# ScalarE divides the probabilities of steps with two equal parts, and one copy of the query latents is issued an iteration earlier

## The chip, the cores and the metric

The kernel runs on one core of a Trainium2 chip. That core has five engines, each with its own queue of instructions, which are tied together by semaphores alone: TensorE (PE; its weight loads, PEld, are listed apart), VectorE (DVE), ScalarE (ACT), GpSimd (POOL) and SyncE (SP), which here only issues DMAs. The metric is device time in microseconds (us), less is better. Three runs of the kernel before gave 1670.16, 1671.16 and 1671.36 us, so the median is 1671.16 us.

## The reference, cut to what matters

The input x is 8 batches of 512 tokens with 128 channels, all in float32. Three layers follow each other: half a feed-forward layer, attention, half a feed-forward layer again.

```python
x = x + 0.5 * ffn(layernorm(x))
x = x + attention(layernorm(x))          # 16 heads
x = x + 0.5 * ffn(layernorm(x))

# attention: one set of queries, three sets of keys and values, mixed by a gate per batch
nq = rms(x @ w_cq) * g_q                 # query latents, 96 wide
a1 = attn(q, k1, v1, causal=True)        # keys from a latent of 32
a2 = attn(q, ks, vs, causal=False)       # keys of the 32 tokens with the highest score
a3 = attn(q, kw, vw, causal=True)        # a second set of keys of all tokens
out = gate[0] * a1 + gate[1] * a2 + gate[2] * a3
```

`attn` is softmax(q k / sqrt(96)) v. The two causal ones are most of the work: for each batch, head and block of 128 queries a row of scores is computed up to the diagonal, the row's maximum is subtracted, the exponential is taken and summed, and the row is divided by its sum.

## The kernel before

A head group of four heads in one batch is an *iteration*: 8 batches by 4 groups make 32 of them. An iteration has 20 *steps*, n = 0 to 19, ten for `a1` and ten for `a3`. A step holds one or two blocks of score rows, at most 512 columns in all. The pattern repeats every five steps: blocks of 128 and 384 columns; one of 512; **two of 256** (the same block of queries for two heads); one of 512; 128 and 384. The steps with two equal parts are thus n = 2, 7, 12 and 17.

A step n passes through the engines in this order:

- PE computes the scores into one of three banks and adds the mask (`score_step`).
- DVE takes the negated row maximum (`max_step`), ACT the exponential with its row sum (`exp_step`), and DVE the reciprocal of the sum (`invert_step`).
- POOL multiplies the exponentials in `probs` by that reciprocal (`normalise_step`), one instruction for a block.
- Four steps behind the scores, PE transposes the divided probabilities into one of two other banks (`transpose_step`, L609), and a step later ACT (even steps) or DVE (odd steps) moves them to `probs_t` (`move_step`).
- At slot 16 and at slot 6 of the next iteration PE multiplies them with the values (`weighted_values`, L620).

Every engine's program is written out by hand as one sequence of *slots*: slot n holds what the engine does while PE computes the scores of step n. In slot n PE does the extra work of that slot, the scores of n and the transposes of n - 4; ACT the move of n - 5 where that is even, the extra work and the exponential of n; DVE the move of n - 5 where that is odd, the extra work, the maximum of n and the reciprocal of n - 1; POOL the division of n - 1 and, in slots 2, 3, 12 and 13, a rotation of keys or queries (L933, L935). The extra work of the slots projects the next iteration's queries and keys, treats the chosen 32 tokens (`a2`; its exponential is L870 on ACT in slot 9, its sum L1266 on DVE in slot 10) and prepares the next batch (layer norm, feed-forward, latents, choice of tokens). All of this waits on semaphores that count steps.

The middle seven batches are a hardware loop: its body holds four iterations and starts at slot 11 of an iteration (`CUT = 11`). Slots 0 to 10 of the very first iteration stand ahead of the loop, and the last batch's four iterations behind it, written out with constant counts. In the loop, the counts that semaphores are compared with are computed by register instructions.

SP issues the loads and the copies that spread projected heads over partitions. For each iteration, `mid` does the queries and first keys of the next one and `head` the second keys of the current one. In a batch's fourth iteration `head` also issues the copy of the next batch's query latents, from `m_nq` to `nqb` (`load_nqb`, L352 to L354), between the first four and the other eight copies of `kwh`. PE first reads it in slot 9 of that iteration (L510, L681).

Of the kernel before, what the change touches and what calls it, by code (L numbers as in the profile page):

```python
# [9 lines left out]
ACT = mybir.ActivationFunctionType  # L10
AX = mybir.AxisListType

B, T, C = 8, 512, 128
# [6 lines left out]
G = H // HG  # L20
# [6 lines left out]
P_RING, T_RING = 5, 2  # L27
# [16 lines left out]
NS = len(STEPS)  # L44
# [12 lines left out]
def parts(n):  # L57
    at = 0
    for a, h, qt in STEPS[n]:
        yield a, h, qt, at, (qt + 1) * 128  # L60
        at += (qt + 1) * 128
# [5 lines left out]

def moved_by(n):
    return n // 2 + 1


PAIR = 20 * 128
# [46 lines left out]
def macaron_kernel(nc, x, wr_t, wk_t, wv_t, mu_r, mu_k, w_lat, w_gate, w_imp, g_q, g_kv,  # L119
                   wc, wq, wl, wp, ident_c, mask_c, block_c, iota_c, cosk_c, sink_c,  # L120
                   coskr_c, sinkr_c, out):
    with ExitStack() as ctx:
# [3 lines left out]
        def sem(name):  # L126
            return ctx.enter_context(nc.semaphore(name))
# [30 lines left out]
        def twice(rows, width):  # L158
# [68 lines left out]
        probs = sb("probs", [128, P_RING * T])  # L227
        lsum = sb("lsum", [128, 2 * NS])
        linv = sb("linv", [128, 2 * NS])
# [27 lines left out]
            sem(n) for n in ("s_s2t", "s_m2", "s_d2", "s_p2", "s_l2", "s_p2t"))  # L257
        s_s, s_mx, s_exp, s_t = sem("s_s"), sem("s_mx"), sem("s_exp"), sem("s_t")
        s_ev = {True: sem("s_ev_vector"), False: sem("s_ev_scalar")}
        s_o, s_linv, s_norm, s_acc, s_linv2, s_n2 = (  # L260
            sem(n) for n in ("s_o", "s_linv", "s_norm", "s_acc", "s_linv2", "s_n2"))
        s_x2 = sem("s_x2")
        s_store = sem("s_store")

# [57 lines left out]
        def _(sp):  # L322
# [20 lines left out]
            def load_wcs(g):  # L343
                sp.dma_start(wcs_s[:], wc[g][:, 0:512]).then_inc(s_wcs, 16)
# [7 lines left out]
            def load_nqb(made):  # L352
                sp.wait_ge(M["nq"], made + 1)
                sp.dma_start(nqb[:], m_nq[:]).then_inc(s_nqb, 16)  # L354
# [63 lines left out]
            def mid(now):  # L418
                new = now.made is not None and now.g == G - 1
                next_heads(now.it + 1, (now.g + 1) % 2, now.it * NS + NS // 2, now.made if new else None)  # L420
                end = now.made is None and now.g == G - 2
                if not end:
                    load_wq((now.g + 2) % G)
                sp.wait_ge(*unit_done(now, "s2t"))
                chosen_heads(now.it + 1)
                if not end:
                    load_wcs((now.g + 2) % G)

            def head(now):
                if not now.first:  # L430
                    sp.wait_ge(s_s, now.it * NS)
                sp.wait_ge(s_kwn, now.it + 1)
                spread(kwh, w_out[:, 0:T], 0, T, s_kwh)
                new = now.made is not None and now.g == G - 1
                if new:
                    load_nqb(now.made)
                window_heads(now.it)
                if not now.first:
                    sp.wait_ge(*unit_done(now, "out", -1))
                    load_wp(now.g)  # L440
                if now.made is None and now.g == G - 1:
                    return
                sp.wait_ge(*unit_done(now, "v1"))
                load_wl((now.g + 1) % G)
                if new:
                    load_ckb(now.made)
                sp.wait_ge(*unit_done(now, "vw"))
                load_wcw((now.g + 1) % G)
                if new:
                    load_xtb(now.made)  # L450
# [10 lines left out]
            with sp.Fori(0, B) as b:  # L461
                at = sp.snap(b * T)
# [11 lines left out]
        def _(pe):  # L474
# [124 lines left out]
            def transpose_step(now, n):  # L599

                it = now.it
                pe.wait_ge(s_norm, it * NS + n + 1)
                m = n - T_RING
                if m >= 0 or not now.first:
                    pe.wait_ge(s_ev[vector_moves(m)], it * (NS // 2) + moved_by(m))
                o = t_bank[n % T_RING]
                p = n % P_RING * T
                for k in range(T // 128):
                    m = pe.transpose(o[:, k * 128:(k + 1) * 128], probs[:, p + k * 128:p + (k + 1) * 128], ident[:])  # L609
                m.then_inc(s_t, 1)  # L610
# [127 lines left out]
            with pe.Fori(0, B - 1) as b:  # L738
                for g in range(G):
                    now = loop_now(b, g)  # L740
                    slots(now, range(CUT, NS))
                    slots(after(now), range(CUT))
            for g in range(G):
                now = last_now(g)
# [39 lines left out]
        def _(act):  # L784
# [4 lines left out]
            def exp_step(now, n):  # L789
# [8 lines left out]
                                       bias=negmax[:, r:r + 1], accum_out=lsum[:, i:i + 1])  # L798
                m.then_inc(s_exp, 1)

            def move_step(now, n):

                act.wait_ge(s_t, now.it * NS + n + 1)
                rows = list(parts(n % NS))
                src = t_bank[n % T_RING]
                if len(rows) == 2 and rows[0][2] == rows[1][2]:
                    a, h, qt, _, _ = rows[0]
                    m = act.activation(place(a, h, 2, qt),
                                       src[:].rearrange("p (j k q) -> p j k q", j=2, q=128), ACT.Copy)
                else:  # L810
                    for a, h, qt, at, w in rows:
                        m = act.activation(place(a, h, 1, qt)[:, 0],  # L812
                                           src[:, at:at + w].rearrange("p (k q) -> p k q", q=128), ACT.Copy)
                m.then_inc(s_ev[False], 1)
# [65 lines left out]
            def slots(now, some):  # L880
                for n in some:
                    if (n >= EV_LAG or not now.first) and not vector_moves(n - EV_LAG):
                        move_step(now, n - EV_LAG)
                    extras(now, n)
                    exp_step(now, n)

            act.wait_ge(s_const, N_CONST)
            act.wait_ge(s_cvt, 3)
# [37 lines left out]
        def _(pool):  # L926
# [33 lines left out]
            steps_done = pool.alloc_register("steps_done")  # L960
            pool.reg_mov(steps_done, CUT)

            def normalise_step(now, n):

                if isinstance(now.it, int):
                    pool.wait_ge(s_linv, now.it * NS + n + 1)
                else:
                    pool.wait_ge(s_linv, steps_done)
                    pool.reg_add(steps_done, steps_done, 1)
                p, i = n % NS % P_RING * T, 2 * (n % NS)  # L970
                for j, (a, h, qt, at, w) in enumerate(parts(n % NS)):
                    cols = probs[:, p + at:p + at + w]
                    m = pool.tensor_scalar(cols, cols, linv[:, i + j:i + j + 1], None, ALU.mult)  # L973
                m.then_inc(s_norm, 1)

            def norm1(c):
                pool.wait_ge(M["var"], c + 1)
# [20 lines left out]

            def slots(now, some):
                for n in some:  # L1000
                    if n or not now.first:
                        normalise_step(now, n - 1)
                    if n in (2, 3):
                        rotate_window(n - 2, now)
                    if n in (12, 13) and not now.last:
                        rotate_queries(n - 12, now.it + 1)
                    if n == 18 and not now.last:
                        rotate_chosen(now.it + 1)
                    if now.made is not None:
                        s = now.s0 + n  # L1010
                        if s == 14:
                            norm1(now.made)
                        if s == 39:
                            norm2(now.made)
                        if s == 54:
                            norm3(now.made)
# [449 lines left out]
```

## Time and profile before

| what | value |
|---|---|
| median of three runs | 1671.16 us |
| profiled execution, its own time | 1674.2 us |
| its span, first to last instruction | 1672.6 us |
| PE busy | 1584.3 us (95%) |
| PEld busy | 1035.9 us (62%) |
| POOL busy | 1328.0 us (79%) |
| DVE busy | 1231.6 us (74%) |
| ACT busy | 966.4 us (58%) |
| mean granted TensorE clock | 0.975 of full |

1.6 us of the profiled execution lie outside its span. "Busy" adds up the lengths of an engine's instructions; an end of a matmul is modelled, so that the starts of PE's instructions are more to be relied on than their lengths. In the rows further down, a bracket at a row's end says how long that engine had been idle ahead of it, and what ended the wait ("issue": nothing that the profile shows).

### The profile page before, as it was taken

How to read it: one execution, taken by the hardware profiler on the slowest of the kernel's cores; microseconds unless marked ns; L12 is line 12 of the kernel's file. 1: busy time of each engine (PE TensorE's matmuls, PEld its weight loads, DVE VectorE, ACT ScalarE, POOL GpSimd, SP SyncE). 2: the span in 40 equal slices, each digit the busy share in tenths (PEclk: the TensorE clock that was granted, in tenths of full speed). 3: DMA queues.
4: the chain of work that ended last, by engine and by line, in shares of the span. 5: the costliest groups of instructions: out<-in, count | busy, mean ns of one | idle time of the engine just before them, and what ended most of it. 6: DMA issues, size and time to landing. Idle time of an engine off the chain costs nothing.

```text
span 1672.6 us, 34435 instructions
## 1 busy us (share of the span) xinstructions
PE 1584.3 (95%) x10016; PEld 1035.9 (62%) x10016; DVE 1231.6 (74%) x3425; ACT 966.4 (58%) x2921; POOL 1328.0 (79%) x1255
## 2 busy tenths in 40 slices
PE   3699999999999999999999999999999999999966
PEld 2366666666666666666666666666666666666644
DVE  3487786778767786787777787778866887667658
ACT  1165665666556665656656666566556655566634
POOL 1198887898878898888878898888888888888841
PEclk9599999999999999999999999999999999999978
DMA  2322222221321222122222222221222123222101
GB/s 60 105 54 64 54 75 74 59 53 47 88 65 50 58 74 76 45 53 64 79 58 62 62 52 73 65 64 50 75 71 58 47 56 93 60 57 61 35 1 50
DMA packets 96993, 102.27 MB, mean 61 GB/s; under 512 B 37408, under 2 KB 55072, under 8 KB 96800
## 3 DMA queue, kind: packets, MB, share of 16 engines
q1 hardware_dynamic: 96800, 99.88, 22.8%
q8 instruction: 99, 1.62, 0.4%
q14 instruction: 94, 0.77, 0.2%
HBM read 27.95 MB, written 2.10 MB: 18 GB/s over the span
## 4 chain that ended last, share of the span: by engine, by line
PE 84%; DVE 9%; issue 4%; ACT 1%; SPq 1%; POOL 1%; DMA 0%; DVEq 0%; ACTq 0%; POOLq 0%
PE bank L588 31%; PE bank L609 15%; PE bank L510 10%; PE bank L620 9%; PE bank L506 6%; PE bank L593 2%; PE bank L500 2%; PE bank L631 2%; PE bank L700 2%; DVE negmax L1237 1%; PE bank L642 1%; PE bank L596 1%; PE bank L536 1%; DVE probs_t L1251 1%; PE bank L569 1%
## 5 line engine op out<-in xcount | busy, mean ns | idle before, releaser
L973 POOL TENSOR_SCALAR probs<-probs,linv 128x256 f32<-128x256 f32 (+3 forms) x1024 | 1115.0, 1102 | 226.3 <-DVE linv L1260 220.6
L797 ACT ACTIVATE probs<-bank,negmax 128x256 f32<-128x256 f32 (+3 forms) x1024 | 534.5, 527 | 521.8 <-DVE negmax L1237 410.4
L588 PE MATMUL bank<-heads 96*128 96x128 f32 (+3 forms) x2048 | 670.7, 439 | 7.2 <-issue 7.1
L1237 DVE TENSOR_REDUCE negmax<-bank 128x1 f32<-128x128 f32 (+2 forms) x768 | 367.3, 506 | 197.9 <-PE bank L596 104.5
L588 PEld LDWEIGHTS bank<-heads 96*128 96x128 f32 x2048 | 320.0, 191 | 166.5 <-issue 139.8
L609 PEld LDWEIGHTS bank<-ident,probs 128*128 128x128 f32 x2560 | 290.4, 141 | 164.9 <-issue 127.4
L609 PE MATMUL bank<-ident,probs 128*128 128x128 f32 x2560 | 387.0, 274 | 4.0 <-ACT probs_t L812 1.7
L797 ACT ACTIVATION_READ_ACCUMULATOR probs<-bank,negmax 128x1 f32 x1024 | 203.6, 199 | 0.0
L1251 DVE COPY probs_t<-bank 128x512 f32<-128x512 f32 (+2 forms) x384 | 179.8, 496 | 2.2 <-PE bank L609 2.2
L812 ACT ACTIVATE probs_t<-bank 128x128 f32<-128x128 f32 (+2 forms) x384 | 159.6, 454 | 13.7 <-issue 9.9
L1232 DVE TENSOR_REDUCE negmax<-bank 128x2 f32<-128x512 f32 x128 | 87.9, 687 | 49.6 <-PE bank L593 46.0
L510 PE MATMUL bank<-nqb,wq_s 96*128 96x512 f32 x192 | 102.4, 618 | 11.0 <-issue 11.0
L593 PE MATMUL bank<-mask_b,ident_b 128*128 128x256 bf16 x384 | 105.6, 275 | 0.0
L510 PE MATMUL bank<-xtb,wcw_s 128*128 128x512 f32 x192 | 100.6, 607 | 0.0
L1260 DVE RECIPROCAL linv<-lsum 128x2 f32<-128x2 f32 (+1 forms) x640 | 98.1, 153 | 2.6 <-ACT probs L797 1.6
L933 POOL TENSOR_TENSOR heads<-heads 128x512 f32<-128x512 f32 x64 | 81.3, 1270 | 18.6 <-DVE heads L1204 18.6
L935 POOL TENSOR_TENSOR heads<-heads 128x512 f32<-128x512 f32 x64 | 87.0, 1359 | 0.0
L620 PE MATMUL bank<-probs_t,vw 128*32 128x512 f32 (+3 forms) x1024 | 77.2, 443 | 0.8 <-DVE probs_t L1251 0.8
L620 PE MATMUL bank<-probs_t,v 128*32 128x512 f32 (+3 forms) x1024 | 75.5, 436 | 0.0
L787 ACT ACTIVATE p2t<-bank 128x512 f32<-128x512 f32 x64 | 38.0, 593 | 49.8 <-PE bank L631 49.6
L596 PEld LDWEIGHTS bank<-mask_b,ident_b 128*128 128x128 bf16 x256 | 25.0, 98 | 62.6 <-issue 62.6
L593 PEld LDWEIGHTS bank<-mask_b,ident_b 128*128 128x128 bf16 x384 | 37.6, 98 | 37.7 <-issue 0.6
(201 smaller groups left out, 1856.2 us busy)
## 6 DMA issues: line engine op xcount, KB each, us to landing
heads<-heads SPq DMA_DIRECT2D x768, 64.0 KB, 2.0
wcs_s<-in_wc SPq DMA_DIRECT2D x32, 256.0 KB, 3.3
wcw_s<-in_wc SPq DMA_DIRECT2D x32, 256.0 KB, 3.1
heads<-k_out SPq DMA_DIRECT2D x128, 64.0 KB, 2.0
ksh<-s_out SPq DMA_DIRECT2D x384, 4.0 KB, 1.7
wq_s<-in_wq SPq DMA_DIRECT2D x32, 144.0 KB, 2.4
heads<-m_ck SPq DMA_DIRECT2D x32, 128.0 KB, 2.1
x_all<-in_x SPq DMA_DIRECT2D x8, 256.0 KB, 4.0
```

Of the source, the lines that this page charges most:

```text
L506: m = pe.matmul(o[:, n * 128:(n + 1) * 128], src[:, n * 128:(n + 1) * 128], w, start=True, stop=True)
L510: ended(pe.matmul(begin(now, name, d)[:], w, src, start=True, stop=True), name)
L588: pe.matmul(o[:, at:at + w], qh[:, h * T + qt * 128:h * T + w], (k1h, kwh)[a][:, h * T:h * T + w], start=(at == 0), stop=False)
L593: m = pe.matmul(blocks[:, ends[0]:ends[1] + 1:ends[1] - ends[0], :], ident_b[:], mask_b[:, None, :].broadcast_to([128, 2, 128]), start=Fal ...
L609: m = pe.transpose(o[:, k * 128:(k + 1) * 128], probs[:, p + k * 128:p + (k + 1) * 128], ident[:])
L620: m = pe.matmul(o_bank[32 * h:32 * h + 32, k * 128:T], v[:, k * 128 + 32 * h:k * 128 + 32 * h + 32], keys_of(a, h, k), start=False, stop=( ...
L797: m = act.activation(probs[:, p + at:p + at + w], s_bank[S_BANK[n]][:, at:at + w], ACT.Exp, bias=negmax[:, r:r + 1], accum_out=lsum[:, i:i ...
L812: m = act.activation(place(a, h, 1, qt)[:, 0], src[:, at:at + w].rearrange("p (k q) -> p k q", q=128), ACT.Copy)
L973: m = pool.tensor_scalar(cols, cols, linv[:, i + j:i + j + 1], None, ALU.mult)
L1237: m = dve.tensor_reduce(negmax[:, r:r + 1], src[:, at:at + w], axis=AX.X, op=ALU.max, negate=True)
L1251: m = dve.tensor_copy(place(a, h, 1, qt)[:, 0], src[:, at:at + w].rearrange("p (k q) -> p k q", q=128))
L1260: dve.reciprocal(linv[:, i:k], lsum[:, i:k]).then_inc(s_linv, 1)
```

## The change

Steps with n % 5 == 2 (2, 7, 12 and 17) are divided by ACT. Its instruction is a Copy with the reciprocal as scale, in place in `probs`, one for each of the two blocks of 256 columns. It stands in slot n + 1, behind the exponential of step n + 1. POOL leaves these steps out; its register that counts steps goes on by two where one is left out. The semaphore that told PE that a step is divided becomes two, one counted by ACT and one by POOL, so that PE's counts for it are no longer those that it computes for the other waits. The copy of the query latents moves from `head` to the end of `mid` of the iteration before.

```diff
+def by_scalar(n):
+    return n % 5 == 2
+NORMS = {True: NS // 5, False: NS - NS // 5}
+def normalised_by(n):
+    pairs = (n + 3) // 5
+    return pairs if by_scalar(n) else n + 1 - pairs
...
 # SP, mid
                     load_wcs((now.g + 2) % G)
+                if now.made is not None and now.g == G - 2:
+                    load_nqb(now.made)
 # SP, head
-                if new:
-                    load_nqb(now.made)
...
 # PE, transpose_step
-                pe.wait_ge(s_norm, it * NS + n + 1)
+                pe.wait_ge(s_norm[by_scalar(n)], it * NORMS[by_scalar(n)] + normalised_by(n))
...
 # ACT
+            def normalise_step(now, n):
+                act.wait_ge(s_linv, now.it * NS + n + 1)
+                p, i = n % NS % P_RING * T, 2 * (n % NS)
+                for j, (a, h, qt, at, w) in enumerate(parts(n % NS)):
+                    cols = probs[:, p + at:p + at + w]
+                    m = act.activation(cols, cols, ACT.Copy, scale=linv[:, i + j:i + j + 1])
+                m.then_inc(s_norm[True], 1)
...
                     exp_step(now, n)
+                    if (n or not now.first) and by_scalar(n - 1):
+                        normalise_step(now, n - 1)
...
 # POOL
-                    if n or not now.first:
+                    if (n or not now.first) and not by_scalar(n - 1):
                         normalise_step(now, n - 1)
```

On ACT, slots 8 and 9 of an iteration: the exponential of step 8 (512 columns), the move of step 4 (two parts, to `probs_t`), and the exponential of the chosen tokens' scores (`p<-p`). Before:

```order
L797 ACTIVATE probs,lsum<-bank,negmax 128x512 [waits s_t,s_mx]
L812 ACTIVATE probs_t<-bank 128x128 [waits s_t]
L812 ACTIVATE probs_t<-bank 128x3x128
L870 ACTIVATE p<-p 128x512 [waits s_d2]
L791 REGISTER_ALU
```

and with the change (L812 is now the exponential, L836 the move, L894 the chosen tokens):

```order
L812 ACTIVATE probs,lsum<-bank,negmax 128x512 [waits s_t,s_mx]
L822 ACTIVATE probs<-probs,linv 128x256 [waits s_linv]
L822 ACTIVATE probs<-probs,linv 128x256
L836 ACTIVATE probs_t<-bank 128x128 [waits s_t]
L836 ACTIVATE probs_t<-bank 128x3x128
L894 ACTIVATE p<-p 128x512 [waits s_d2]
L806 REGISTER_ALU
```

Two instructions that divide step 7 now stand ahead of the move of step 4 and of `p`; the same happens in slots 3, 13 and 18.

On PE, slots 12 and 13 in the loop: scores (`bank<-heads`), mask, and the transposes (`bank<-ident,probs`) of steps 8 and 9. Before:

```order
L577 REGISTER_ALU
L588 MATMUL bank<-heads 128x256 [waits s_exp]
L588 MATMUL bank<-heads 128x256
L593 MATMUL bank<-mask_b,ident_b 128x2x128
L605 REGISTER_ALU [waits s_norm]
L609 MATMUL bank<-ident,probs 128x128 [waits s_ev_scalar]
L609 MATMUL bank<-ident,probs 128x128 x3
L691 REGISTER_ALU
L510 MATMUL bank<-ckb,wl_s 128x512 [waits s_ropeq,s_wl]
L577 REGISTER_ALU
L588 MATMUL bank<-heads 128x512 [waits s_exp]
L596 MATMUL bank<-mask_b,ident_b 128x128
```

and with the change the stretch from the mask of slot 12 to the transposes of slot 13:

```order
L608 MATMUL bank<-mask_b,ident_b 128x2x128
L617 ISA
L620 REGISTER_ALU [waits s_norm_pool]
L624 MATMUL bank<-ident,probs 128x128 [waits s_ev_scalar]
L624 MATMUL bank<-ident,probs 128x128 x3
L706 REGISTER_ALU
L525 MATMUL bank<-ckb,wl_s 128x512 [waits s_ropeq,s_wl]
L592 REGISTER_ALU
L603 MATMUL bank<-heads 128x512 [waits s_exp]
L611 MATMUL bank<-mask_b,ident_b 128x128
L617 REGISTER_ALU
L624 MATMUL bank<-ident,probs 128x128 [waits s_ev_vector,s_norm_pool]
```

One more register instruction (L617) stands between the mask and the transposes of nearly every step; the loop's body has 70 more instructions on PE than before, and no matmul more or less.

On SP, from the copies of the chosen tokens' keys (`ksh`) at the end of the third iteration's `mid` to the copies of `kwh` (`heads<-heads`) in the fourth's `head`, with the change:

```order
L381 DMA ksh<-s_out 32x32 x11
L359 DMA wcs_s<-in_wc 128x512
L368 REGISTER_ALU
L369 DMA nqb<-m_nq 96x512 [waits s_m_nq]
L448 REGISTER_ALU
L381 DMA heads<-heads 32x512 [waits s_kwn,s_s]
L381 DMA heads<-heads 32x512 x3
L381 DMA heads<-heads 32x512 [waits s_addw]
```

Before, the copy to `nqb` stood between the `x3` and the `[waits s_addw]` at the end; it has gone ahead of four copies.

## Rows read from the trace of the kernel before

**Rows 1.** Busy time by stage: us, then PE, PEld, DVE, ACT, POOL, clock, DMA, GB/s.
```profile
720.00:760.00 40.00, 40.00 (x264) 25.64 (x262) 33.53 (x95) 24.71 (x79) 35.69 (x35) 1.00 0.18 46
```

**Rows 2.** Waits: engine, line, waited for: us in total, times, longest us.
```profile
PE bank L510 <- issue: 11.0, 6, 2.0
...
PE bank L609 <- POOL probs L973: 0.9, 1, 0.9
...
PEld bank L609 <- POOL probs L973: 16.7, 50, 1.6
```

**Rows 3.** Order of time, PE: two half iterations, in the loop and behind it.
```profile
735.67 2.36 PE L620 MATMUL bank<-probs_t,v 128*32 128x512 f32 x32
...
754.96 0.60 PE L500 MATMUL bank<-ident,m_xn 128*128 128x128 f32 x4
...
756.91 2.36 PE L620 MATMUL bank<-probs_t,vw 128*32 128x512 f32 x32
...
1502.06 2.36 PE L620 MATMUL bank<-probs_t,v 128*32 128x512 f32 x32
...
1522.87 2.36 PE L620 MATMUL bank<-probs_t,vw 128*32 128x512 f32 x32
```

**Rows 4.** Groups by shape, POOL: busy us, mean ns, idle before.
```profile
L973 POOL TENSOR_SCALAR probs<-probs,linv 128x256 f32<-128x256 f32 x256 | 234.1, 926 | 39.9 <-DVE linv L1260 39.9
```

**Rows 5.** Order of time, ACT: scaled copies within SBUF, and an exponential.
```profile
504.51 0.72 ACT L822 ACTIVATE m_xr<-m_xt,om 128x512 f32<-128x512 f32 x1
505.12 0.71 ACT L823 ACTIVATE m_xk<-m_xt,om 128x512 f32<-128x512 f32 x1
...
1576.22 0.47 ACT L797 ACTIVATE probs<-bank,negmax 128x256 f32<-128x256 f32 x1 [1.02 <-DVE negmax L1232]
1576.60 0.19 ACT L797 ACTIVATION_READ_ACCUMULATOR probs<-bank,negmax 128x1 f32 x1
```

**Rows 6.** Order of time, a fourth iteration's slots 9 to 14, ACT.
```profile
623.66 0.65 ACT L812 ACTIVATE probs_t<-bank 128x128 f32<-128x128 f32 x2
624.19 0.64 ACT L870 ACTIVATE p<-p 128x512 f32<-128x512 f32 x1
```

**Rows 7.** The same stretch, DVE, then PE.
```profile
625.50 0.68 DVE L1266 TENSOR_REDUCE lsum<-p 128x16 f32<-128x512 f32 x1
...
632.07 0.66 DVE L1181 TENSOR_TENSOR m_kr<-m_xin,m_xn 1x512 f32<-1x512 f32 x1
...
632.12 0.60 PE L609 MATMUL bank<-ident,probs 128*128 128x128 f32 x4
632.79 1.05 PE L562 MATMUL bank<-ident,m_kr 1*128 1x1 f32 x8
```

**Rows 8.** Order of time, the last iteration's slots 9 and 10: ACT, PE, DVE.
```profile
1579.48 0.65 ACT L812 ACTIVATE probs_t<-bank 128x128 f32<-128x128 f32 x2
...
1580.27 0.63 PE L609 MATMUL bank<-ident,probs 128*128 128x128 f32 x4 [0.17 <-ACT probs_t L812]
...
1580.68 0.69 DVE L1266 TENSOR_REDUCE lsum<-p 128x16 f32<-128x512 f32 x1 [0.25 <-ACT p L870]
```

**Rows 9.** Order of time, slot 19 and the slot 0 behind it: ACT, PE.
```profile
1555.70 0.65 ACT L812 ACTIVATE probs_t<-bank 128x128 f32<-128x128 f32 x2
...
1557.80 0.60 PE L609 MATMUL bank<-ident,probs 128*128 128x128 f32 x4
```

**Rows 10.** Order of time, PE behind the last scores.
```profile
1603.27 1.12 PE L609 MATMUL bank<-ident,probs 128*128 128x128 f32 x4 [0.89 <-POOL probs L973]
```

**Rows 11.** Order of time around the copy of the query latents: ACT, SP's queue, PE.
```profile
598.55 0.67 ACT L787 ACTIVATE m_nq<-bank,gqs_s 96x512 f32<-96x512 f32 x1
...
610.76 2.72 SPq L366 DMA_DIRECT2D heads<-heads  x4
...
613.59 0.53 SPq L354 DMA_DIRECT2D nqb<-m_nq  x1
...
621.71 1.02 PE L510 MATMUL bank<-nqb,wq_s 96*128 96x512 f32 x2
```

More of the change, by code:

```diff
@@ L259, in macaron_kernel @@
         s_ev = {True: sem("s_ev_vector"), False: sem("s_ev_scalar")}
-        s_o, s_linv, s_norm, s_acc, s_linv2, s_n2 = (
-            sem(n) for n in ("s_o", "s_linv", "s_norm", "s_acc", "s_linv2", "s_n2"))
+        s_o, s_linv, s_acc, s_linv2, s_n2 = (
+            sem(n) for n in ("s_o", "s_linv", "s_acc", "s_linv2", "s_n2"))
+        s_norm = {True: sem("s_norm_scalar"), False: sem("s_norm_pool")}
         s_x2 = sem("s_x2")
@@ L961, in _, with count_on @@
             pool.reg_mov(steps_done, CUT)
+            def count_on(n):
+                k = 1
+                while by_scalar(n + k):
+                    k += 1
+                return k
             def normalise_step(now, n):
@@ L968, in normalise_step @@
                     pool.wait_ge(s_linv, steps_done)
-                    pool.reg_add(steps_done, steps_done, 1)
+                    pool.reg_add(steps_done, steps_done, count_on(n))
                 p, i = n % NS % P_RING * T, 2 * (n % NS)
@@ L973, in normalise_step @@
                     m = pool.tensor_scalar(cols, cols, linv[:, i + j:i + j + 1], None, ALU.mult)
-                m.then_inc(s_norm, 1)
+                m.then_inc(s_norm[False], 1)
             def norm1(c):
```

## The prediction

> **What bounds the kernel now.** I read four views, in this order: the busy time by stage, the waits, PE in order of time, and the other engines at the places where the change puts or takes work. In a stage of 40 us within the loop PE is busy for all 40.00 us at the full clock, POOL for 35.69, ACT for 24.71 [rows 1]. The reader should not stop there, since the ends of matmuls are modelled. What shows that PE is the bound is its starts. From one product with the values to the next, a half iteration, PE takes 21.24 us in the loop (735.67 to 756.91) and 20.81 us behind it (1502.06 to 1522.87). The first has one extra unit of four transposes [rows 3]; four transposes cost 0.43 to 0.44 us, so without them both take 20.8 us. One half holds register instructions and the next batch's preparation on DVE, ACT and POOL, the other neither, and PE goes at the same pace: there it waits for nobody.
>
> Then the waits. POOL, the engine that is relieved, delays PE's matmuls by 0.9 us in the whole run, once, at the end. The weight loads are said to wait 16.7 us for it, in 50 places [rows 2], but a weight load is issued while the matmul ahead of it still runs. PE's largest regular stall, 11.0 us in six, is the way back to the head of the loop and waits for no engine [rows 2].
>
> So I look for two things: where PE does wait for another engine, and whether ACT's new work reaches such a place.
>
> **The change part by part.**
>
> *POOL loses work.* Four steps in each of 32 iterations are 128 steps of two instructions, 256 of 0.926 us each: 237 us of POOL's time, or 7.4 us of an iteration [rows 4]. They lie beside PE's work. What PE can get back is at most the 0.9 us that it waited, in the drain behind the last scores [rows 10]. There the exponential of the last step is itself pushed back by ACT's division of step 17, so I take 0.2 us of it: -0.2.
>
> *ACT gains work.* The trace has no scaled copy of 256 columns. Two scaled copies of 512 from SBUF to SBUF start 0.61 us apart (504.51, 505.12); an exponential of 256 keeps ACT for 0.38 us until its accumulator is read (1576.22 to 1576.60) [rows 5]. A pair thus keeps ACT between 2 x 0.38 = 0.76 and 2 x 0.61 = 1.22 us. 256 columns fewer than 512 take it close to the lower one: I take 0.78 us, or 3.1 us in an iteration. Its wait for the reciprocal should be over when it comes up, as DVE takes it right behind the maximum that the exponential ahead of it needs. Behind the pair are queued the next move, the slot's extra work and the next exponential. Who waits for these, slot by slot:
>
> - Slots 3 and 13: the next exponential waits for DVE's maximum anyway, and that idle time hides the pair. Nothing.
> - Slot 18: the move of step 14 starts at 1555.70 and takes 0.65 us. It would start at 1556.48 and end at 1557.13. PE's transposes of step 16 need it at 1557.80 [rows 9]; their first weights load 0.11 us sooner. That leaves 0.56 us. Even a pair of 1.22 us would leave 0.1. Nothing, but this is the thinnest cover.
> - Slot 8: behind the pair come the move of step 4 and the exponential of the chosen tokens (L870). In rows 6 that one ends at 624.83, and DVE sums its result at 625.50 (L1266), so there is 0.67 us of room [rows 6, 7]. With 0.78 us and 0.03 for the semaphore DVE comes 0.14 us late. In most iterations nobody waits for that. In the fourth iteration of each loop pass DVE then runs without a gap up to L1181, for whose result PE waits before L562: 0.67 us from 632.12 to 632.79 for four transposes that otherwise take 0.44 [rows 7]. So there DVE's lateness is PE's: 7 x 0.14 = +1.0.
> - In the last iteration there is no projection of a next one, PE comes sooner, and it already waits for ACT's move of step 4 (1580.27), as DVE does for L870 (1580.68) [rows 8]. The whole pair lands there: +0.8.
>
> *PE's register instructions.* 70 more in the loop's body, 490 in all. The two half iterations above show that those present now cost nothing, hidden behind matmuls already queued. I count the new ones at nothing. With that cover gone, each might cost as much as one of the eight instructions of four transposes, 0.43 / 8 = 0.054 us: 26 us.
>
> *The copy of the query latents.* ACT has `m_nq` ready at 599.2, SP issues the copy at 613.59, and PE first reads `nqb` at 621.71 [rows 11]; eight us of room. Moved, it costs SP the same 0.53 us ahead of the four copies at 610.76 rather than behind them. These come half a microsecond later, the eight behind them at the same time. The wait for `m_nq` has long been met by then, so nothing is held up behind it. Nothing, of either sign.
>
> The sum: -0.2 + 1.0 + 0.8 = +1.6 us. The profiled execution took 1674.2 us (span 1672.6 and 1.6 around it); it becomes 1675.8. It is 3.0 us above the median of the runs, 1671.16, so for the median I forecast **1672.8 us**. A difference of under 0.2%, 3.3 us, I call the same, since that is about what this measurement can tell from no change.
>
> The terms' bounds: with a pair of 1.22 us the last two become 7 x 0.58 = 4.1 and 1.2, and the drain gives nothing: +5.3. With all of the 0.9 us given back and no lateness at all: -0.9. The likeliest case alone reaches from 1670.3 to 1676.5.
>
> **A rule on how busy PE is.** The 40.00 of 40 us in rows 1 are matmul time, and the weight loads there are busy for 25.64. The Trainium skill, "Perfetto Trace Analysis", section "Identifying the Most-Contended Engine", says that matmul busy time is no good measure of how near TensorE is to its peak, and that the busy share of weight loads is one. By that rule PE has a third of its time left here, and POOL, 89% busy in that stage, is the engine to relieve. The starts in rows 3 speak against taking it so here; as a rival its price follows.
>
> **The rivals.**
>
> *Faster, because POOL sets the pace* (chance 0.07). If PE's weight loads really are held up by POOL, the 16.7 us in 50 places come back: 1671.2 - 16.7 = 1654.5 us. For it: POOL is the busiest engine after PE, and works off a backlog behind each rotation. Against it: the matmuls behind those weight loads show 0.9 us, and both halves of rows 3 take the same time.
>
> *Faster at the head of the loop* (0.06). The stall of 11.0 us in six is not explained by the profile, and the loop's bodies change their length on PE, ACT and POOL. If it were halved, 5.5 us would go: 1665.7. It could as well grow by as much.
>
> *Slower, because ACT falls behind at the transposes' banks* (0.11). The place is slot 0: the transposes of step 16 wait for ACT's move of step 14. It decides from a pair of 0.78 + 0.56 = 1.34 us on, which an unforeseen wait for the reciprocal could bring. At POOL's price for a pair, 1.85 us, it is 0.5 us in 31 places, 7 x 1.2 before L562 and 1.9 in the last iteration: 26 us, so 1697. At the near end, a pair of 1.34 us, it is 7 x 0.7 + 1.3 = 6 us, 1677. Against it: no row of ACT for 256 columns is near that.
>
> *Slower through PE's register instructions* (0.04): 26 us, 1697, from the point where PE's sequencer is no longer ahead of its matmuls. Against it: rows 3.
>
> **How the numbers follow.** The likeliest case, PE stays the bound and loses one to two microseconds, has what is left, 0.72. Of these I count 0.62 within 0.2%, 0.09 slower (its upper bound is +5.3) and 0.01 faster. The rivals add 0.13 faster; of the slower ones' 0.15 I give 0.05 to sizes that stay within 0.2%. That makes faster 0.14, same 0.67, slower 0.19. The range of eight in ten has to hold the likeliest case with its bounds and the near ends of the loop and ACT rivals: 1666 to 1677.5.
>
> **What would show it.** Right: POOL busy some 237 us less, ACT some 100 us more, and PE's half iterations still at 20.8 us; DVE idle before L1266 for 0.1 to 0.2 us with ACT's L870 as the releaser in nearly all iterations; PE's wait before L562 at 0.3 to 0.4 us instead of 0.23; the move of step 14 some 0.8 us later and no bracket at the transposes behind it. Wrong: a pair on ACT that keeps it for over 1.3 us; brackets at L609 that name ACT in every iteration (the slower rival); weights of the transposes that no longer name POOL together with shorter half iterations (the faster one); half iterations longer in the loop than behind it (registers); another length of the stall at the loop's head.

## The result: slower by 18 us, in two places

| kernel | median, us | runs | ratio to before, 95% interval |
|---|---|---|---|
| before | 1671.26 (1670.16 to 1672.05) | 4 | |
| after | 1689.49 (1688.12 to 1693.58) | 4 | 1.0109 [1.0096, 1.0122] |

The forecast was 1672.8 us, and the time lies outside its range. The work moved as foreseen. The page's line of busy times after shows it: POOL has 226.7 us less than before (1328.0), ACT 91.5 us more (966.4).

```profile
PE 1588.3 (94%) x10016; PEld 1037.5 (61%) x10016; DVE 1241.3 (74%) x3425; ACT 1057.9 (63%) x3177; POOL 1101.3 (65%) x999
```

The groups of ACT by shape give the new pair's instructions (busy us, mean ns, idle before). A pair keeps ACT for 0.80 us, from its start to the start of the move behind it (675.79 and 676.59 further down), where 0.78 was forecast:

```profile
L822 ACT ACTIVATE probs<-probs,linv 128x256 f32<-128x256 f32 x256 | 115.3, 502 | 0.0
```

The waits after, those that answer to [rows 2] and two more, then DVE's wait for POOL's `m_rstd`, the reciprocal standard deviations of the next batch's rows, before and after (us in total, times, longest). In the changed kernel `transpose_step` is L624, `features` L525 and ACT's move L836.

```profile
PE bank L525 <- issue: 14.8, 6, 2.6
...
PE bank L624 <- ACT probs_t L836: 6.9, 11, 1.2
PE bank L577 <- DVE m_kr L1214: 6.7, 8, 5.2
...
PEld bank L624 <- POOL probs L1006: 12.5, 39, 0.6
```

```profile
DVE m_xn L1066 <- POOL m_rstd L928: 19.6, 8, 3.1
```

```profile
DVE m_xn L1099 <- POOL m_rstd L954: 5.3, 8, 1.3
```

Two stand out: the stall at the loop's head, 11.0 us before, is 14.8 after, and the transposes now wait for ACT's moves 6.9 us (1.7 before). Where the time is can be measured better by the starts of PE's products with the values, the way of [rows 3]. A loop pass has eight half iterations; four of them got longer. Here are a half of the start of a third iteration (153.38 to 175.37) and one with the loop's head (467.37 to 497.44), order of time, after:

```profile
153.38 2.36 PE L635 MATMUL bank<-probs_t,v 128*32 128x512 f32 x32
...
175.37 2.36 PE L635 MATMUL bank<-probs_t,vw 128*32 128x512 f32 x32
...
467.37 2.36 PE L635 MATMUL bank<-probs_t,vw 128*32 128x512 f32 x32
...
497.44 2.36 PE L635 MATMUL bank<-probs_t,v 128*32 128x512 f32 x32
```

| half iteration, us | before | after | times |
|---|---|---|---|
| into a batch's third iteration | 21.24 | 21.99 | 7 |
| into its fourth | 22.05 | 22.35 | 7 |
| slots 6 to 16 of the fourth | 25.56 | 25.71 | 7 |
| slots 6 to 16 of the first, with the loop's head (mean) | 27.63 | 29.37 | 6 |

7 x (0.75 + 0.30 + 0.15) = 8.4 us, 6 x 1.74 = 10.4, the last iteration +0.8 (22.43 to 23.21), the last half behind it -0.9 (14.89 to 14.01; experiment 2, the same work on ACT, has 14.47, so it is not certain that this is the change's): 18.7 us. From the first to the last of these products the traces show 18.1 (1498.1 and 1516.2), the medians 18.2. The two profiled executions as wholes lie only 14.8 us apart (1674.2 and 1688.99), since the one before took 1.9 us longer ahead of the first product and 1.4 behind the last.

One half got shorter, that into a batch's second iteration: from 23.2 to 23.0 us in three of its seven places (the other four had 23.0 before). There DVE prepares the next batch's rows and waits for POOL's `m_rstd`, 19.6 us in all before and 5.3 after; its next maximum, ACT's exponential and ACT's move follow behind. So POOL's relief reaches PE here, as far as the waits show it; no run tests this alone. The other halves are the same within 0.1; behind the loop they still take 20.81 (1518.34 to 1539.15).

**The loop's head.** ACT and PE in order of time, before, then after:

```profile
670.91 0.65 ACT L812 ACTIVATE probs_t<-bank 128x128 f32<-128x128 f32 x2
...
673.09 0.60 PE L609 MATMUL bank<-ident,probs 128*128 128x128 f32 x4
675.69 1.12 PE L510 MATMUL bank<-nqb,wq_s 96*128 96x512 f32 x2 [2.01 <-issue]
```

```profile
675.79 0.90 ACT L822 ACTIVATE probs<-probs,linv 128x256 f32<-128x256 f32 x2
676.59 0.64 ACT L836 ACTIVATE probs_t<-bank 128x128 f32<-128x128 f32 x2
...
677.97 0.60 PE L624 MATMUL bank<-ident,probs 128*128 128x128 f32 x4
...
680.87 1.53 PE L525 MATMUL bank<-nqb,wq_s 96*128 96x512 f32 x2 [2.30 <-issue]
```

The transposes of step 6 are the last that PE does before the branch, and no wait is seen at them. Yet the first matmul behind the branch starts 2.90 us behind their start instead of 2.60, while its distance to the end of ACT's move of step 4 has not grown (3.64 us, 4.13 before). The stall is followed by a stretch at the lower of TensorE's two clock levels: the granted clock of the 10 us behind the second head is 0.83 before (10 us at 1.2 and 2.4 GHz mixed) and 0.70 after (us, then PE, PEld, DVE, ACT, POOL, clock, DMA share, GB/s; before, then after).

```profile
481.90:491.90 10.00, 10.00 (x42) 5.93 (x43) 7.50 (x25) 4.97 (x14) 6.44 (x7) 0.83 0.08 20
```

```profile
484.33:494.33 10.00, 10.00 (x35) 6.27 (x36) 6.75 (x23) 4.17 (x12) 5.27 (x5) 0.70 0.08 20
```

Over the six heads it is 1.00, 0.83, 0.83, 1.00, 0.83, 0.83 before, and 0.83, 0.70, 0.83, 0.68, 0.83, 0.68 after. So 3.8 us of the heads' 10.4 are the stall itself. Some 0.9 are the half's own growth without a loop (24.69 to 24.84, experiments 10 and 12), and the 5.7 that are left the slower matmuls: over the half without a loop and its stall, a half with the head loses 0.3 to 0.4 us where the clock is 1.00, 1.4 to 1.5 where it is 0.83 and 2.6 to 2.9 where it is 0.70 or 0.68. The length of the stall does not settle which it is: before, 1.92 us were followed by 1.00 and 1.58 us by 0.83. So the mean half with the head differs from execution to execution. It is 27.6, 27.6 and 26.95 in three kernels that are alike at the head (before, experiments 1 and 3), 29.4, 29.4 and 28.95 in three with the late move (after, experiments 2 and 4); on average the difference is 1.84, or 11 us in six.

**Slot 0 of a third iteration.** Before, then after: ACT's exponential of step 18, the division, the move of step 14, and PE's transposes of step 16.

```profile
357.27 0.69 ACT L797 ACTIVATE probs<-bank,negmax 128x512 f32<-128x512 f32 x1 [1.64 <-DVE negmax L1237]
...
357.94 0.65 ACT L812 ACTIVATE probs_t<-bank 128x128 f32<-128x128 f32 x2
...
358.74 0.60 PE L609 MATMUL bank<-ident,probs 128*128 128x128 f32 x4
```

```profile
357.91 0.69 ACT L812 ACTIVATE probs<-bank,negmax 128x512 f32<-128x512 f32 x1 [1.64 <-DVE negmax L1270]
...
358.58 0.90 ACT L822 ACTIVATE probs<-probs,linv 128x256 f32<-128x256 f32 x2
...
359.38 0.64 ACT L836 ACTIVATE probs_t<-bank 128x128 f32<-128x128 f32 x2
...
360.08 0.66 PE L624 MATMUL bank<-ident,probs 128*128 128x128 f32 x4 [0.54 <-ACT probs_t L836]
```

After, the transposes start as soon as the move lets them, 0.70 us behind its start. Before it was 0.80: a cover of 0.10 us. In [rows 9] it is 2.10, a cover of 1.40 in the same measure. The difference is DVE, which in this iteration takes the mean and variance of the next batch's rows in these slots, so that the exponential of step 18 waits 1.64 us for its maximum.

### The profile page after: what moved, and what is told of

Same layout as the page of the kernel before. It is cut to its first block, busy times and chain, and to the rows that moved or that the text cites. A ratio compares the mean times of both kernels' runs of the same rounds, so it can differ in the third digit from the quotient of the medians.

```text
span 1687.4 us, 34813 instructions
## 1 busy us (share of the span) xinstructions
PE 1588.3 (94%) x10016; PEld 1037.5 (61%) x10016; DVE 1241.3 (74%) x3425; ACT 1057.9 (63%) x3177; POOL 1101.3 (65%) x999
## 4 chain that ended last, share of the span: by engine, by line
PE 80%; DVE 10%; issue 4%; ACT 3%; SPq 1%; DMA 0%; POOL 0%; DVEq 0%; ACTq 0%; POOLq 0%
PE bank L603 29%; PE bank L624 14%; PE bank L525 10%; PE bank L635 9%; PE bank L521 6%; PE bank L608 2%; PE bank L515 2%; PE bank L646 2%; PE bank L715 2%; DVE negmax L1270 2%; PE bank L657 1%; DVE negmax L1265 1%; ACT probs L822 1%; DVE probs_t L1284 1%; PE bank L551 1%
## 5 line engine op out<-in xcount | busy, mean ns | idle before, releaser
L1006 POOL TENSOR_SCALAR probs<-probs,linv 128x128 f32<-128x128 f32 (+2 forms) x768 | 892.0, 1171 | 472.5 <-DVE linv L1293 471.1
L812 ACT ACTIVATE probs<-bank,negmax 128x256 f32<-128x256 f32 (+3 forms) x1024 | 533.6, 527 | 457.0 <-DVE negmax L1270 335.9
L624 PEld LDWEIGHTS bank<-ident,probs 128*128 128x128 f32 x2560 | 290.3, 142 | 173.0 <-issue 133.5
L624 PE MATMUL bank<-ident,probs 128*128 128x128 f32 x2560 | 387.6, 274 | 9.0 <-ACT probs_t L836 6.9
L812 ACT ACTIVATION_READ_ACCUMULATOR probs<-bank,negmax 128x1 f32 x1024 | 204.8, 200 | 0.0
L836 ACT ACTIVATE probs_t<-bank 128x128 f32<-128x128 f32 (+2 forms) x384 | 159.1, 452 | 13.0 <-issue 11.4
L525 PE MATMUL bank<-nqb,wq_s 96*128 96x512 f32 x192 | 104.7, 629 | 14.9 <-issue 14.8
L822 ACT ACTIVATE probs<-probs,linv 128x256 f32<-128x256 f32 x256 | 115.3, 502 | 0.0
L525 PE MATMUL bank<-xtb,wcw_s 128*128 128x512 f32 x192 | 100.5, 606 | 0.0
L959 POOL TENSOR_TENSOR heads<-heads 128x512 f32<-128x512 f32 x64 | 81.3, 1270 | 18.2 <-DVE heads L1237 18.2
L961 POOL TENSOR_TENSOR heads<-heads 128x512 f32<-128x512 f32 x64 | 81.0, 1266 | 0.0
L802 ACT ACTIVATE p2t<-bank 128x512 f32<-128x512 f32 x64 | 38.0, 593 | 45.8 <-PE bank L646 45.2
L611 PEld LDWEIGHTS bank<-mask_b,ident_b 128*128 128x128 bf16 x256 | 25.2, 98 | 63.3 <-issue 63.3
```

What stands on the lines that cost most here:

```text
L525: ended(pe.matmul(begin(now, name, d)[:], w, src, start=True, stop=True), name)
L812: m = act.activation(probs[:, p + at:p + at + w], s_bank[S_BANK[n]][:, at:at + w], ACT.Exp, bias=negmax[:, r:r + 1], accum_out=lsum[:, i:i ...
L822: m = act.activation(cols, cols, ACT.Copy, scale=linv[:, i + j:i + j + 1])
L836: m = act.activation(place(a, h, 1, qt)[:, 0], src[:, at:at + w].rearrange("p (k q) -> p k q", q=128), ACT.Copy)
```

## The experiments

Theory 1 at the outset: the 70 register instructions make the way back through PE's loop longer. Theory 2: ACT's work does it.

**1. The register instructions alone, in the kernel before.** POOL divides everything, but counts on two semaphores:

```
-                pe.wait_ge(s_norm, it * NS + n + 1)
+                pe.wait_ge(s_norm[by_scalar(n)], it * NORMS[by_scalar(n)] + normalised_by(n))
...
-                m.then_inc(s_norm, 1)
+                m.then_inc(s_norm[by_scalar(n % NS)], 1)
```

> The kernel before, in which GpSimd still divides every step but counts steps 2, 7, 12 and 17 on one semaphore and the others on a second, so that TensorE's loop body has the 70 further register instructions of the changed kernel and nothing else is changed. Theory 1 (the loop head's stall and the clock behind it come from those instructions): the stall ahead of the first window projection of a pass is 2.3 to 2.6 us six times instead of 1.6 to 2.05, the matmuls behind it run at the lower clock level after every head, and the time is 1671 + 6 x 1.65 = about 1681 us; no transposes wait for ScalarE in slot 0. Theory 2 (the heads grow because ScalarE is late around them; register instructions cost nothing): 1671 us, heads as before.

Measured: 1671.88 us, ratio 1.0001 [0.9992, 1.0009]. The wait at the head is as before:

```profile
PE bank L525 <- issue: 10.7, 6, 2.0
```

**2. The change without them.** ACT counts by five and POOL skips a number, so PE compares with the old values:

```
-                pe.wait_ge(s_norm[by_scalar(n)], it * NORMS[by_scalar(n)] + normalised_by(n))
+                pe.wait_ge(s_norm[by_scalar(n)], it * NS + n + 1)
...
-                m.then_inc(s_norm[True], 1)
+                m.then_inc(s_norm[True], 5)
...
-                m.then_inc(s_norm[False], 1)
+                m.then_inc(s_norm[False], 2 if by_scalar((n - 1) % NS) else 1)
```

> The changed kernel, but ScalarE adds 5 to its semaphore for each division and GpSimd adds 2 behind a step that it left out, so that TensorE's waits compare with the same values as in the kernel before and its loop body has 70 register instructions fewer, as many as before. Theory 1: heads back at 1.6 to 2.05 us, 1689 - 10 = about 1679 us; the transposes of step 16 still wait about 0.5 us for ScalarE's move of step 14 in slot 0 of each batch's third iteration, and of the fourth by 0.2 to 0.4. Theory 2: heads at 2.3 to 2.6 us and 1689 us as with the change whole.

Measured: 1691.87 us, 1.0110 [1.0095, 1.0125], with the heads of the changed kernel:

```profile
PE bank L525 <- issue: 14.8, 6, 2.9
```

Theory 1 is out from both sides: 70 register instructions in a pass cost nothing that shows, there or not (the interval of experiment 1 is 1.5 us to either side).

**3. The moved copy alone.** `load_nqb` moved as in the change, all else as before.

> The kernel before with only the copy of the query latents issued in a batch's third iteration. Both theories: 1671 us, within 1 us. If the head's growth came from the moved copy (a rival to both): about 1681 us with heads at 2.3 to 2.6 us.

Measured: 1671.64 us, 0.9999 [0.9990, 1.0008]. It costs nothing and brings nothing.

**4. Step 17 divided behind the move of step 14.**

```
                         move_step(now, n - EV_LAG)
+                    if n == 19:
+                        normalise_step(now, 17)
...
-                    if (n or not now.first) and by_scalar(n - 1):
+                    if (n or not now.first) and by_scalar(n - 1) and n != 18:
```

> The changed kernel, but ScalarE divides step 17 one slot later, behind the move of step 14 in slot 19 (same work, same count). Theory 1 with its second half (the pair of step 17 stands ahead of the move of step 14, and the transposes of step 16 wait for that move): the waits in slot 0 of the third and fourth iteration go, 7 x (0.70 + 0.37) = 7.5 us, and nothing takes their place, since the transposes of step 17 come about 1 us behind those of step 16: about 1682 us, heads unchanged at 2.3 to 2.6 us. Rival (step 18's exponential is late by VectorE's work for the next batch, and the move would be late without the pair too): 1689 us, within 1.5.

Measured: 1680.20 us, 1.0052 [1.0040, 1.0065]: 9 us back. The half into the third iteration is at 21.24 again, which is 7 x 0.75 = 5.3 us of it; the heads' stalls are not shorter (14.9 us). The same slot 0 as above:

```profile
357.65 0.65 ACT L836 ACTIVATE probs_t<-bank 128x128 f32<-128x128 f32 x2
...
358.18 0.91 ACT L822 ACTIVATE probs<-probs,linv 128x256 f32<-128x256 f32 x2
...
358.44 0.60 PE L624 MATMUL bank<-ident,probs 128*128 128x128 f32 x4
```

The move comes first and the transposes have no bracket. The half into the fourth iteration stays at 22.35: there the wait only changes its place, to a projection that waits 0.2 us for ACT (1.5 us in seven).

**5 and 6. Step 7 divided behind the move of step 4; then both.** Theory 3 was formed here, from the distances at the heads: PE's instruction stream stands at the last wait ahead of the branch, that for the move of step 4, and the way back counts from there. Theory 4 is the rival: the transfer that ACT's copy of the query features sets off slows it. The edit is that of 4 with 9, 7 and 8 for 19, 17 and 18.

> The changed kernel, but ScalarE divides step 7 one slot later, behind the move of step 4 in slot 9 (all else of the change as it is, step 17 too). Theory 3 (register instructions being out: TensorE's instruction stream stands at the transposes of step 6, the last wait ahead of the loop's branch, until ScalarE's move of step 4 has ended, and the loop's first matmul comes some 3.6 to 4.2 us behind that end; the pair of step 7 stands ahead of this move and so moves the whole way back): the stall at the loop's head falls from 2.3 to 2.7 us to 1.6 to 2.05, and with the clock behind it some 6 x 1.0 to 1.7 us come back: 1679 to 1684 us. Theory 4 (the way back is slowed by the transfer of the query features, which ScalarE's copy in slot 10 sets off, and that copy stays late): heads stay at 2.3 to 2.7 us, 1689 us. The waits for the move of step 14 in slot 0 stay in both.

> The changed kernel with both divisions, of steps 7 and 17, one slot later, behind the moves of steps 4 and 14. Theory 3: the gains of both add up, 1680.2 - 6 to 10 = 1670 to 1674 us, that is about the kernel before: the change would then cost only where ScalarE's divisions stand ahead of its moves. Theory 4: 1680 us, as with step 17 alone put later.

Measured: 1679.12 us, 1.0049 [1.0035, 1.0062], and with both 1674.20 us, 1.0012 [1.0003, 1.0021]. A head of the first:

```profile
671.18 0.65 ACT L836 ACTIVATE probs_t<-bank 128x128 f32<-128x128 f32 x2
...
671.71 0.91 ACT L822 ACTIVATE probs<-probs,linv 128x256 f32<-128x256 f32 x2
...
673.93 0.61 ACT L802 ACTIVATE heads<-bank 128x512 f32<-128x512 f32 x1
...
675.69 1.12 PE L525 MATMUL bank<-nqb,wq_s 96*128 96x512 f32 x2 [1.74 <-issue]
```

From the end of the move (671.83) to the matmul it is 3.86 us. Over all six heads this distance is 3.7 to 4.2 before, 3.6 to 4.0 after and 3.6 to 4.0 here; it stays. From the start of the transposes it is 2.2 to 2.65, 2.9 to 3.2 and 2.1 to 2.5. From the end of ACT's copy of the query features (L802, theory 4) it is 1.6 to 2.1 before and 1.7 to 2.1 after, but 0.9 to 1.3 here. Theory 4 is out. What remains of the change with both, about 2.6 us, is the 0.30 and 0.15 in seven places each (3.2 us) and the last iteration, with slightly shorter heads against it (27.4 on the mean in this trace).

The trace shows the way back itself, too. The queue `q8`, which the page calls one of instructions, moves packets of 16 KB. At each of the 48 heads of eight kernels (before, after, experiments 1 to 6) one of them starts 1.1 to 1.7 us behind the end of the move of step 4, takes 0.9 to 1.4 us, and PE's first matmul starts 1.5 to 1.7 us behind its end. Here are the queue's lines between 672.70 and 675.69 before, and between 678.35 and 680.87 after (packets, MB, time as a share of 16 engines):

```profile
q8 instruction: 1, 0.02, 3.0%
```

```profile
q8 instruction: 1, 0.02, 2.4%
```

Before, the packet starts at 672.74 and lands at 674.17, after at 678.40 and 679.36. At this head it starts 0.35 us ahead of the transposes of step 6 before, 0.43 us behind their start after, and 0.39 us ahead of them in experiment 5 (672.97): it follows the move and not the transposes, whose matmuls are still queued when PE's stream is already past them. What a packet holds the profile does not say.

**7 and 8. PE's program written out, seven passes in a row, in the kernel before and in that of 6.**

```
-            with pe.Fori(0, B - 1) as b:
+            for b in range(B - 1):
```

> The kernel before, in which TensorE's program is written out for all seven passes without a loop (the other engines keep theirs; no register instructions are left on TensorE). Theories 3 and 4 (the stall at the head is the way back through TensorE's instructions): no stall and no fall of the clock at the six heads, 1671 - 6 x (1.8 + 1.1) = about 1654 us. Rival (the stall hides a wait for the other engines' ways back, which stay): part of it reappears as a wait for VectorE, ScalarE or GpSimd at the same places, 1660 to 1671 us. A program three times as long could also be read too slowly: over 1671 us, with stalls all along it.

> The changed kernel with the divisions of steps 7 and 17 behind the moves, and TensorE's program written out without a loop. If the change brings nothing beside its two misplaced divisions: equal to the kernel before written out, within 3 us (about 1654). If GpSimd's relief is worth something once the heads are gone: below it.

Measured: 1670.09 us, 0.9987 [0.9978, 0.9996], and 1670.64 us, 0.9997 [0.9988, 1.0006]: the two are equal, but neither is near the 1654 us of theories 3 and 4. The stalls at the head are gone, and the rival of the expectation is what happened. A few steps on, ACT comes off its own way back 1.68 us late, and PE waits for its move. ACT and PE in experiment 7:

```profile
675.40 0.60 ACT L812 ACTIVATE probs_t<-bank 128x512 f32<-128x512 f32 x1 [1.68 <-issue]
...
676.14 0.63 PE L609 MATMUL bank<-ident,probs 128*128 128x128 f32 x4 [1.28 <-ACT probs_t L812]
```

**9 and 10. Two and four programs written out, in the kernel before.** The edit of 7 in ACT's program too; then in DVE's and POOL's as well.

> The kernel before with TensorE's and ScalarE's programs written out without a loop. With TensorE's alone the stalls of 1.6 to 2.05 us went, but the transposes of step 8 then waited 1.2 to 1.5 us, and those of step 10 some 0.9 us, for ScalarE's move, which came 1.7 us late off ScalarE's own way back. Theory 3 (each engine's way back stands for itself, and the slowest one left sets the head): both waits go, about 1670 - 6 x 2.2 = 1657 us, unless VectorE's way back is next: then part of it is a wait for the maxima or for the odd moves, 1657 to 1668 us. Rival (long programs are read too slowly, or the time lies elsewhere): 1668 us or more.

> The kernel before with the programs of TensorE, ScalarE, VectorE and GpSimd written out without a loop (only SyncE's keeps its own). Theory 3: no engine has a way back to wait for, the six heads cost nothing, 1671 - 6 x (1.8 + 1.1) = 1654 us, within 3 us. Rival: as with two of them, or longer, if VectorE's longer program is read too slowly.

With two: 1668.99 us, 0.9985 [0.9976, 0.9994], in the range of the expectation's rival and not of theory 3. Now it is DVE that comes back late, and PE waits for the bank that DVE reads:

```profile
676.29 0.69 DVE L1203 TENSOR_TENSOR heads<-bank,sink 128x512 f32<-128x512 f32 x1 [1.94 <-issue]
676.90 0.68 DVE L1204 TENSOR_TENSOR heads<-bank,cosk 128x512 f32<-128x512 f32 x1
...
677.73 1.10 PE L510 MATMUL bank<-ckb,wl_s 96*128 96x512 f32 x2 [0.81 <-DVE heads L1204]
```

With all four: **1653.83 us, 0.9891 [0.9876, 0.9907]**, 17 to 18 us below before, and the fastest kernel of this study. The place of the old stall, PE in experiment 10:

```profile
666.40 0.60 PE L609 MATMUL bank<-ident,probs 128*128 128x128 f32 x4
666.84 0.60 PE L500 MATMUL bank<-ident,p 128*128 128x128 f32 x4
667.27 1.03 PE L588 MATMUL bank<-heads 96*128 96x256 f32 x4
```

The half with the head takes 24.69 us instead of 27.63: 6 x 2.94 = 17.6 us, all of the gain within what the heads vary by.

**11 and 12. The kernel of 6, and the change itself, with all four written out.**

> The changed kernel with the divisions of steps 7 and 17 behind the moves, and all four programs written out without a loop. If GpSimd's relief is worth nothing (TensorE sets the pace): as the kernel before written out, plus the 2.6 us by which this kernel with loops stands above before, so about 1657 us. If GpSimd's relief shows once the heads are gone: below the kernel before written out.

> The changed kernel itself with all four programs written out without a loop. Theory 3 (step 7's pair costs only by holding TensorE's stream ahead of the way back; step 17's pair costs 7 to 9 us in slot 0 whatever the loop): 1654 + 9 + 2.6 = about 1665 us, that is 11 us above the kernel before written out, against 18 with loops. Rival (step 7's pair also costs within a pass): 1672 us, 18 above.

Measured: 1656.01 us, 0.9902 [0.9887, 0.9917], and 1660.79 us, 0.9933 [0.9920, 0.9947]. The change then costs 7 us instead of 18; theory 3 had said 11, the rival 18. The half with the head is 24.84 beside 24.69, so the pair of step 7 costs next to nothing without a loop; that into the third iteration is 21.97 beside 21.24, 5.1 us in seven, and that into the fourth 22.13 beside 22.09, no longer 0.30 above. That into the second is shorter in all seven places, 22.99 beside 23.16 (1.2 us). And still, with the divisions well placed, POOL has 221 us less to do than in experiment 10 (1108.2 against 1329.4), and the time is 2.2 us longer:

```profile
PE 1571.5 (95%) x10016; PEld 1029.6 (62%) x10016; DVE 1238.8 (75%) x3425; ACT 1058.0 (64%) x3177; POOL 1108.2 (67%) x999
```

## Why the prediction was wrong, step by step

- *PE sets the pace, POOL's relief is worth nothing*: held but for 0.2 us in three places, which seem to come through DVE's wait for POOL, a path that the prediction did not have. Weight loads name POOL in 39 places instead of 50; experiment 11 against 10 says the same without the loop (no gain in time, 1.2 us in one kind of half). By the rule of the Trainium skill ("Perfetto Trace Analysis", "Identifying the Most-Contended Engine"), that TensorE's headroom is judged by the busy share of its weight loads and the engine with the highest occupancy is to be optimized first, POOL (79% before) would come ahead of TensorE (weight loads 62%); the measurement decides against that here.
- *The pair's length, 0.78 us*: held, 0.80.
- *Slot 18, "nothing"*: failed. The step called this the thinnest cover and read it from [rows 9], one iteration of the last batch, where no next batch is prepared. Read in the third iteration, 358.74 less 357.94 is 0.80, of which the move needs 0.70: a cover of 0.10 us, and 0.80 - 0.10 = 0.70 in seven places, 5 us: the row was in the trace before. The first half of [rows 3] (735.67 to 756.91) is even one of these seven. That PE did not wait there was right, but an equal pace says nothing of how thin the cover is. Experiment 4 settles it. The mechanism was the prediction's slower rival, ACT's move of step 14 at slot 0, but that was said to decide from a pair of 1.34 us on.
- *Slot 8*: right in the terms that it had, wrong in one that it left out. Before the codes (L562, now L577) PE loses 7 x 0.15 = 1.0 us, and DVE's sum (L1266, now L1299) starts 0.03 us behind the end of ACT's exponential of the chosen tokens in 25 of 32 iterations, as forecast; in the last iteration it is +0.8. What it left out is that the move of step 4, now 0.8 us later, is the last thing that PE's stream waits for ahead of the loop's branch, although the transposes behind that wait show none: in the rows before, the move ends at 671.56 and they start at 673.09, with other matmuls in between. Lost: 10.4 us by the halves (10 us by experiment 5).
- *The loop's head as a rival*: only its gain got a price and a chance. "It could as well grow by as much" named the loss, 5.5 us, but no case of the numbers held it, and the slower clock behind a stall, readable in the 0.83 of the windows before, was not in it. Another length of this stall stood among the signs of being wrong, and it came.
- *PE's register instructions, nothing*: held (experiments 1 and 2). *The moved copy, nothing*: held (3). *Slots 3 and 13*: held; no other half got longer. *The drain, -0.2*: too small to tell.
- The half into the fourth iteration, +0.30, was not among the steps at all: slot 18 again, in an iteration in which DVE is late too. The transposes of step 16 wait 0.09 us for ACT's move (L836) there, and for no one before.

By their ratios experiments 5 and 4 give back 10 and 9.5 us one at a time, but 16 together, so some 3 us fall to either. Why is open; by the change of the lower clock the six heads alone differ by as much between executions (26.95 on the mean in experiment 3, 27.63 before: 4 us in six).

## What to carry to other kernels

A cover is read in every kind of iteration, and above all in the one where the engine ahead of the wait has most to do; the smallest decides. At a loop's end, ask which wait is the last one ahead of the branch: an engine that is late there moves the whole way back, even where its consumer's queue shows no wait. And where the waits at a loop's head bear no engine's name, writing out one engine's program only hands the stall to the next; take all that have a way back of their own.

## What the runs showed of the hardware

- Each engine has its own way back to the head of a loop: PE stands for 1.6 to 2.05 us before, ACT for 1.68 and DVE for 1.94 us in the rows of 7 and 9. Six passages cost 18 us, 11.0 of it in PE's stalls and most of the rest through the lower clock behind them. The Trainium skill ("Runtime: NRT & Kernel Launch", "Instruction fetch mechanics") says that branching breaks the sequential prefetch of instructions, that a taken branch to a place not yet fetched stalls the engine until it is fetched, and that this is one reason why kernels prefer full unrolling. The traces agree: at all 48 heads a 16 KB packet of `q8` comes ahead of the first matmul. Written out for PE alone it brought 1.5 us, for all four engines 18.
- A program written out is not read too slowly: PE's without a loop has no stall from a head on. The profile's queue `q8` moved 81 packets instead of 99 as soon as PE's program was written out, and no fewer when others followed; `q14` fell from 94 to 78 with ACT's and to 69 with all four.
- The stream waits at the last semaphore ahead of the branch while matmuls are still queued: at 48 heads of eight kernels the packet of `q8` starts 1.1 to 1.7 us, and the first matmul 3.6 to 4.3 us, behind the end of the move that releases it. In 29 of the 30 heads with the early move (before, experiments 1, 3, 5 and 6) the packet starts ahead of the transposes, in all 18 with the late one (after, experiments 2 and 4) behind their start. The branch itself is not in the profile.
